# Score sums of a graph attention layer: how the leaky rectifier is split between ScalarE and VectorE, and how the counts are loaded

### What is the reference?

```python
def _L1_gnn_ref(inputs, W, a, edge_index):
    h = inputs * W
    s_src = h @ a[:D]
    s_dst = h @ a[D:]
    score = s_src[src] + s_dst[dst]
    edge_e = jnp.exp(jax.nn.leaky_relu(score, negative_slope=ALPHA))     # ALPHA = 0.2
    e_rowsum = jax.ops.segment_sum(edge_e, src, num_segments=N)
    h_prime = jax.ops.segment_sum(edge_e[:, None] * h[dst], src, num_segments=N)
    h_prime = h_prime / e_rowsum[:, None]
    return jax.nn.elu(h_prime)

x = _layernorm(x + _L1_gnn_ref(x, L1_gnn_W, L1_gnn_a, edge_index), axis=-1)
```

### Which lines change?

The exponent max(s,0)*0.8 + 0.2*s with s = s_src + s_dst is split otherwise. The term 0.2 s_src, which is the same for all weights of a src node and so cancels in the division by their sum, is no longer added. `z` becomes relu(s_src + s_dst), and the exponential takes 0.8 as its scale. ScalarE computes the rectifier of the first part of the columns, VectorE that of the second part, as one tensor_scalar (add, max). The counts are loaded in two DMAs for each block, one for each part, and each waits only for its own part to be free. Semaphores are kept by part, and the order in the loops changes.

```diff
--- before.py
+++ after.py
@@ -1517,7 +1517,7 @@
                 then(nc.vector.tensor_tensor(sq[:, :, :], k["val"][:, :, 0:F],
                                              a2row[:, :].unsqueeze(1).to_broadcast([P, NBK, F]), ALU.mult))
                 then(nc.vector.tensor_reduce(sd[:, :], sq[:, :, :], AX.X, ALU.add))
-                then(nc.vector.tensor_scalar(k["sdst"][:, 0, :], sd[:, :], 0.8, None, ALU.mult))
+                then(nc.vector.tensor_copy(k["sdst"][:, 0, :], sd[:, :]))
                 then(nc.vector.tensor_scalar(k["sdst"][:, 1, :], sd[:, :], 0.2, None, ALU.mult))
 
             @block.tensor
@@ -1549,19 +1549,21 @@
         w_ = sb("ss_w", [P, 2, NP])
         val = sb("ss_val", [P, 2, W65])
         acc = ps("ss_acc", [P, 7, BANK])
-        loaded, relued, added, exped, val_ready, summed = (
-            [sem(f"ss_{x}{s}") for s in range(2)]
-            for x in ("loaded", "relued", "added", "exped", "val_ready", "summed"))
-        weighed = [[sem(f"ss_weighed{s}_{c}") for c in range(2)] for s in range(2)]
+        val_ready, summed = ([sem(f"ss_{x}{s}") for s in range(2)] for x in ("val_ready", "summed"))
+        loaded, bent, exped, weighed = ([[sem(f"ss_{x}{s}_{c}") for c in range(2)] for s in range(2)]
+                                        for x in ("loaded", "bent", "exped", "weighed"))
         waited = sem("ss_waited")
         done = sem("ss_done")
         with nc.Block() as block:
             @block.sync
             def _(sp):
                 def load(h, s):
+                    rows = bass.ds((2 * h + s) * P, P)
                     for c in range(2):
+                        cs = columns(c)
                         sp.wait_ge(weighed[s][c], h)
-                    sp.dma_start(cnt[:, s, :], d["counts"][bass.ds((2 * h + s) * P, P), :]).then_inc(loaded[s], 16)
+                        sp.sem_inc(waited, 1)
+                        sp.dma_start(cnt[:, s, cs], d["counts"][rows, cs]).then_inc(loaded[s][c], 16)
                 over_blocks(sp, load)
 
             @block.gpsimd
@@ -1575,58 +1577,54 @@
             @block.scalar
             def _(act):
 
-                def relu(h, s, c):
-                    cs = columns(c)
-                    act.wait_ge(weighed[s][c], h)
-
+                def bend(h, s):
+                    cs = columns(0)
+                    act.wait_ge(weighed[s][0], h)
                     act.sem_inc(waited, 1)
-                    nc.scalar.activation(z[:, s, cs], k["toprow"][:, cs], ACT.Relu, scale=0.8,
-                                         bias=k["sdst"][:, 0, bass.ds(2 * h + s, 1)]).then_inc(relued[s], 1)
+                    nc.scalar.activation(z[:, s, cs], k["toprow"][:, cs], ACT.Relu,
+                                         bias=k["sdst"][:, 0, bass.ds(2 * h + s, 1)]).then_inc(bent[s][0], 1)
 
                 def exp(h, s, c):
                     cs = columns(c)
-                    act.wait_ge(added[s], 2 * h + c + 1)
+                    act.wait_ge(bent[s][c], h + 1)
                     act.sem_inc(waited, 1)
-                    nc.scalar.activation(z[:, s, cs], z[:, s, cs], ACT.Exp,
-                                         bias=k["sdst"][:, 1, bass.ds(2 * h + s, 1)]).then_inc(exped[s], 1)
-                for c in range(2):
-                    relu(0, 0, c)
+                    nc.scalar.activation(z[:, s, cs], z[:, s, cs], ACT.Exp, scale=0.8,
+                                         bias=k["sdst"][:, 1, bass.ds(2 * h + s, 1)]).then_inc(exped[s][c], 1)
+                bend(0, 0)
                 with act.Fori(0, NBK // 2) as h:
                     for s in range(2):
-                        for c in range(2):
-                            relu(h + s, 1 - s, c)
-                            exp(h, s, c)
-                for c in range(2):
-                    exp(NBK // 2, 0, c)
+                        exp(h, s, 0)
+                        bend(h + s, 1 - s)
+                        exp(h, s, 1)
+                exp(NBK // 2, 0, 0)
+                exp(NBK // 2, 0, 1)
                 act.wait_ge(done, 1)
                 for i, (a, w) in enumerate(SPANS):
                     nc.scalar.copy(k["sums"][0:W65, a:a + w], acc[0:W65, i, 0:w])
 
             @block.vector
             def _(dve):
-                def add(h, s, c):
-                    cs = columns(c)
-                    dve.wait_ge(relued[s], 2 * h + c + 1)
-                    nc.vector.scalar_tensor_tensor(out=z[:, s, cs], in0=k["toprow"][:, cs], scalar=0.2, in1=z[:, s, cs],
-                                                   op0=ALU.mult, op1=ALU.add).then_inc(added[s], 1)
+                def bend(h, s):
+                    cs = columns(1)
+                    dve.wait_ge(weighed[s][1], h)
+                    nc.vector.tensor_scalar(z[:, s, cs], k["toprow"][:, cs], k["sdst"][:, 0, bass.ds(2 * h + s, 1)], 0.0,
+                                            ALU.add, ALU.max).then_inc(bent[s][1], 1)
 
                 def weigh(h, s, c):
                     cs = columns(c)
-                    dve.wait_ge(exped[s], 2 * h + c + 1)
-                    dve.wait_ge(loaded[s], 16 * h + 16)
+                    dve.wait_ge(exped[s][c], h + 1)
+                    dve.wait_ge(loaded[s][c], 16 * h + 16)
                     dve.wait_ge(summed[s], 2 * h)
-
                     nc.vector.scalar_tensor_tensor(out=w_[:, s, cs], in0=z[:, s, cs], scalar=3e38, in1=cnt[:, s, cs],
                                                    op0=ALU.min, op1=ALU.mult).then_inc(weighed[s][c], 1)
-                for c in range(2):
-                    add(0, 0, c)
+                bend(0, 0)
                 with dve.Fori(0, NBK // 2) as h:
                     for s in range(2):
-                        for c in range(2):
-                            add(h + s, 1 - s, c)
-                            weigh(h, s, c)
-                for c in range(2):
-                    weigh(NBK // 2, 0, c)
+                        weigh(h, s, 0)
+                        bend(h + s, 1 - s)
+                        weigh(h, s, 1)
+                weigh(NBK // 2, 0, 0)
+                weigh(NBK // 2, 0, 1)
 
             @block.tensor
             def _(pe):
```

### What does the profiler show before the change?

How to read it: one execution, slowest core, us unless ns; L and a number is a source line. 1 busy time by engine, 2 the same in 40 slices (tenths; PEclk the granted TensorE clock), 3 DMA queues, 4 the chain that set the end, 5 groups by cost and what they waited for, 6 DMA issues and landing times. The chain is left out here.

```text
span 2949.4 us, 37096 instructions
## 1 busy us (share of the span) xinstructions
PE 1851.5 (63%) x7042; PEld 1039.3 (35%) x7043; DVE 2135.1 (72%) x3760; ACT 1819.6 (62%) x2345; POOL 1009.8 (34%) x985
## 2 busy tenths in 40 slices
PE   3466665487876676378556666666666666640746
PEld 1243443333333222122234344434444344420746
DVE  4698896699996787579827677777777777756334
ACT  0077777388886444189647787888888788850010
POOL 1001010000000011032137777777777777753000
PEclk8688887577665899589867777787777777865868
DMA  2044544135443999056326666666666666640716
GB/s 88 23 167 150 181 162 174 45 139 190 172 180 124 377 371 360 1 195 230 131 84 190 191 191 194 202 198 202 193 196 201 189 197 200 202 136 18 281 66 224
DMA packets 303359, 517.07 MB, mean 175 GB/s; under 512 B 40978, under 2 KB 239458, under 8 KB 290458
## 3 DMA queue, kind: packets, MB, share of 16 engines
q1 hardware_dynamic: 269402, 421.04, 41.0%
q0 software_dynamic: 26720, 54.65, 7.8%
q10 hardware_dynamic: 7200, 40.96, 3.6%
HBM read 282.58 MB, written 236.39 MB: 176 GB/s over the span
## 5 line engine op out<-in xcount | busy, mean ns | idle before, releaser
L1814 POOL DMA_INDIRECT es_got<-w,es_idx x808 | 842.5, 1043 | 340.5 <-issue 331.6
L1950 PE MATMUL en_pv<-en_sq,avg 128*128 128x512 f32 x202 | 179.2, 984 | 349.1 <-ACT en_sq L2057 349.1
L1411 PE MATMUL acc<-src_hot,dst_hot 128*128 128x401 f16 x1008 | 229.6, 394 | 131.2 <-DVE src_hot L1383 101.9
L1383 DVE TENSOR_SCALAR src_hot<-iota,col_key 128x400 f16<-128x400 f16 x1008 | 248.9, 327 | 0.0
L812 PE MATMUL pd_dn<-hT,pd_lhs 66*128 66x512 f32 (+1 forms) x350 | 211.8, 778 | 32.8 <-DVE pd_top L915 27.5
L1411 PEld LDWEIGHTS acc<-src_hot,dst_hot 128*128 128x128 f16 x1008 | 148.8, 150 | 212.2 <-issue 192.1
L2085 ACT COPY es_rows<-es_rp 128x512 f32<-128x512 f32 x202 | 118.2, 585 | 150.9 <-PE es_rp L1932 148.6
L2014 DVE TENSOR_TENSOR es_lg<-es_dn,es_w2p 128x512 f32<-128x512 f32 x101 | 69.5, 688 | 188.7 <-PE es_w2p L1906 184.0
L1068 PE MATMUL ns_acc<-ns_w,ns_val 128*65 128x512 f32 (+1 forms) x350 | 160.2, 609 | 66.7 <-DVE ns_w L1028 66.7
L1950 PEld LDWEIGHTS en_pv<-en_sq,avg 128*128 128x128 f32 x202 | 40.3, 249 | 368.1 <-issue 355.1
L1068 PE MATMUL ss_acc<-ss_w,ss_val 128*65 128x512 f32 (+1 forms) x350 | 146.0, 564 | 37.3 <-DVE ss_w L1619 24.6
(11 more groups left out here) (500 smaller groups left out, 4668.7 us busy)
## 6 DMA issues: line engine op xcount, KB each, us to landing
rows<-es_rows SPq DMA_DIRECT2D x202, 256.0 KB, 2.7
counts_part<-cbuf SPq DMA_DIRECT2D x50, 800.0 KB, 3.7
near<-pd_out SPq DMA_DIRECT2D x25, 1600.0 KB, 6.2
ns_near<-near SPq DMA_DIRECT2D x25, 1600.0 KB, 9.8
ns_cnt<-counts_part SPq DMA_DIRECT2D x25, 1600.0 KB, 6.7
ss_cnt<-counts_part SPq DMA_DIRECT2D x25, 1600.0 KB, 6.7
n_ct<-turned ACTq DMA_DIRECT2D x50, 800.0 KB, 6.1
lg_plane<-es_lg SPq DMA_DIRECT2D x101, 256.0 KB
```

Source lines behind the costliest of these rows:

```text
L1383: TS(src_hot[:, s, i, 0:PART].unsqueeze(1), k["iota16"][:, 0:PART].unsqueeze(1), k["col_key"][:, bass.ds(BATCH * b + i, 1)], None, ALU.is_ ...
L1411: last = nc.tensor.matmul(flat[:, bass.ds(places[i], PART + 1)], dst_hot[:, s, :, i], src_hot[:, s, i, 0:PART + 1], start=False, stop=Fals ...
L1814: pool.indirect_dma_start(got[:, s, t, half * 2 * F:(half + 1) * 2 * F], None, d["w23"], bass.IndirectOffsetOnAxis(ap=idx[:, s, half, t:t ...
L1950: nc.tensor.matmul(pv[:, :], avg[:, :], sq[:, :], start=True, stop=True).then_inc(var, 1)
```

### How long did it take before?

| | before |
|---|---|
| time, median of 3 runs | 2952.64 us (2951.35 to 2956.76) |
| span of the profiled execution | 2949.4 us |
| PE (TensorE matmul) busy | 1851.5 us (63%) |
| DVE (VectorE) busy | 2135.1 us (72%) |
| ACT (ScalarE) busy | 1819.6 us (62%) |
| POOL (GpSimd) busy | 1009.8 us (34%) |
| first start of a `score_sums` activation, last matmul start into `ss_acc` of a block | 1259.1 us, 1449.2 us |

### What was expected?

The prediction took VectorE at 6.98 us a block as the bound, passing to TensorE, closely followed by ScalarE and loads, at 5.7; 25 blocks save 32 us, so 2952.6 - 32 = 2920.6 us, range 2907 to 2939.

### What happened to the run time?

Change in run time: -1.7%.

The kernel after takes 2899.9 us (median of 4 runs, 2897.3 to 2915.6) against 2953.4 us before (2951.4 to 2956.8). The ratio is 0.983, with a 95% interval of 0.981 to 0.986, a saving of 41 to 57 us. Ratios go by the fast runs: one slower run, of 2948.8 us, is left out of the ratio of the kernel with one load for each block.

What follows compares the result with a forecast made beforehand.

Steps and rivals of the forecast that it cites:

- VectorE set the pace before: Score-sum stage: VectorE, busy all of 20 us, sets 6.98 us a block; 25 blocks make 174.5 of the stage's 190 us.
- one column per 0.96 ns: VectorE's new tensor_scalar: 744 ns for 1008 columns was called less than this rate allows; 1.1 us estimated for 1664.
- TensorE becomes the limit, with ScalarE close behind: Stage after the change: TensorE needs perhaps 5.4 us a block back to back, ScalarE about 5.2, VectorE about 4.5.
- 5.7 us a block: Pace expected in the stage after the change, where TensorE, ScalarE and the loads meet, in place of 6.98.
- The term, 25 times the gain of a block: Saving in the stage: 25 x (6.98 - 5.7) = 32 us, all of it on the path.
- Start and drain (15 us) stay: The stage's start and drain, 15 us, were expected to remain unchanged.
- The likeliest time: Whole kernel: 2952.6 - 32 = 2920.6 us, predicted as 2921.
- the best case: Stage at 5.4 us a block and less stall at its start: whole kernel about 2907 us.
- the loads' throughput, 4.8 us a block: DMA in the stage, at a share of 0.69, needs about 4.8 us a block.
- The way to the other side: TensorE, waiting in other gaps, gets half the clock: 10.8 us a block, about 3048 us; chance of slower 0.05.

### Why was the prediction right in direction and too small in size?

**The main cause.** The stage of the score sums went from 190.1 to 141.4 us, because its pace went from 6.98 us a block, set by VectorE, to 5.38, set by TensorE, and because a stall of about 8 us early in the stage was lost with it. From first rectifier to first matmul the stage needs 2.7 us less (9.7 to 7.0), and from first to last matmul 46.0 less (180.4 to 134.4). Of the 46.0, about 9.1 come with GpSimd's copies of `val` (with them taken out of the loop of the kernel before, first to last matmul took 171.3): 8.2 are VectorE's one long wait and 1 is the 0.04 us by which the copies lengthened each block. The other 36.9 are the pace.

**VectorE set the pace before: right, with ScalarE closer behind than it looks.** VectorE was busy for all of a 20 us stretch. But with the adds dropped, the loads split and all rectifiers left on ScalarE, the pace only went to 6.8 us a block: ScalarE was less than 0.2 us behind, so that both had to be relieved. The new tensor_scalar over 1664 columns took 1.08 us, where 1.1 had been estimated from one over 1008 columns (744 ns); the add of the same width had taken 1.89. (The "one column per 0.96 ns" beside that estimate stands in no row; the 1.1 follows from the 744 ns without it.) The Trainium skill, in "VectorE: DVE Perf Modes", section "Mode 2×_2P — use both read ports for one tensor", says that an f32 tensor_scalar from SBUF to SBUF runs at two elements a cycle while a tensor_tensor does not; by the clock on that page, 0.96 GHz, 1664 columns would be 0.87 us and a fixed part, an estimate. The traces agree: from 1008 to 1664 columns the time grew by 0.51 ns a column, where two elements a cycle at 0.96 GHz make 0.52.

**TensorE becomes the limit, with ScalarE close behind: right, and shown.** After the change TensorE was busy 20.00 of 20 us. With one of seven banks of matmuls left out it stopped being the limit, the pace fell to ScalarE's 5.22 us a block, and the stage to 136.2 us.

**5.7 us a block: too slow, the first step that missed.** The forecast worked out 5.4 us a block for matmuls back to back and then added 0.3, because four engines of nearly equal load were expected to disturb each other. They did not: TensorE ran from first to last matmul without a wait of over 0.1 us, at 5.38. That two buffers between any two engines, and a VectorE free for a tenth of the time, are what kept it fed is likely but was not tested. The term, 25 times the gain of a block, would have been 40 us at 5.38 in place of 32; 36.9 of them show between first and last matmul, where there are only 24 steps from block to block, the last of them short in the kernel before, and the matmuls of the last block took the same 5.3 us in both.

**"Start and drain (15 us) stay": wrong, the larger miss.** These 15 us were what is left of 190 when 25 periods of 6.98 are taken away. They were taken for fixed costs, but after the change the same remainder, 141.4 less 25 times 5.38, is 6.9 us. The likeliest time had no term for this; only the best case had one, of about 6 us, as "less stall at the start". What went was the stall and some of the start. A GpSimd copy of 65 columns needs 0.24 us beside an idle VectorE; one of them took 18.6 us in the kernel before, during eleven VectorE instructions without a pause. TensorE waited 12.6 us for it and VectorE then 8.2 us for TensorE, which went on at half its clock for the first 4.8 us (granted clock 0.53 from 1295 to 1300 us, 7 matmuls; in the next 5 us 1.00 and 15 matmuls). A second trace of the kernel before, and one with only the loads split, show such a copy again (19.4 us) and the same wait of TensorE (12.6 us). With the copies taken out of the loop the stage took 180.9 us in place of 190.1. After the change VectorE has pauses, and the longest copy takes 1.9 us; that the pauses are the reason wasn't tested by itself. The 2.7 us at the start were not foreseen either: the first exponential no longer follows three rectifier passes of ScalarE and an add.

**The three parts of the change need each other.** Split loads alone leave the stage at 189.3 us. Split loads and the dropped adds, with all rectifiers on ScalarE, give 174.7 us and a kernel of 2931.9 us: ScalarE, with four activations a block, is busy 19.97 of 20 us. Moving the late columns' rectifier to VectorE brings the other 33.3 us, but in full only with the split: with all but the split, that is with one load for each block, the stage takes 159.2 us and the kernel 2920.2, since VectorE waits 23.7 us for loads that land 7.0 us after they are issued. The forecast had no price for the split. It compared the loads' throughput, 4.8 us a block, with the period, and not their latency with the time that a buffer is free.

**The way to the other side did not come.** The forecast gave a chance to TensorE getting half the clock when its gaps change: after the change the granted clock was 1.00 from 1259 us to 1390. It went the other way: half the clock had been granted in the kernel before, around TensorE's 12.6 us pause. That cost some 2.4 of VectorE's 8.2 us (an estimate, half of the 4.8 us run at the lower level), and a second trace bears it out: there 3.0 us were run at the lower level, 1.8 less, and VectorE's wait was 7.3 us, 0.9 less.

**What is left.** 2920.6 was forecast; 4.9 us more of pace, 9.1 with the copies and 2.7 of start make about 2904, which is also 0.983 times the time before. The median of 2899.9 lies 4 us below, within the scatter of the stages ahead, which end between 1248.2 and 1259.1 us in the eight traces of this study.

**What stays open.** Why the copy is kept out for over 18 us once in the stage, while later copies of the same kernel get through in 2.0 us beside a VectorE just as busy, isn't shown; nor is that it is the SBUF port. The Trainium skill, "SBUF — State Buffer", section "Who interferes with whom", says that a VectorE instruction with two SBUF inputs contends with a GpSimd instruction that reads SBUF. VectorE's adds and weighings are such instructions, and the traces agree in that the median copy takes 2.0 us beside a VectorE without pauses and 0.24 us when VectorE has only two weighings a block. In the kernel after the median is 1.0 us.

### What carries over to other kernels?

When one engine sets the pace of a double-buffered loop, work out for every other engine its busy time per pass, run back to back: the longest is the next pace to expect, and here it was reached without loss (5.38 us) once the loads were released by parts. Compare also the time from issue to landing of each load with the time that its buffer is free at the new period: here the split of the loads was worth nothing at 6.98 us a block and 17.8 us over the stage at 5.38. When two engines are nearly equal, relieving one gains little. What is left of a stage after pace times passes is not a fixed cost until the trace shows what it was: look for a single long wait in it, and for the granted clock behind that wait.

### What did the runs show that was not expected?

- A GpSimd copy of 128x65 f32 took 0.24 us beside a resting VectorE, 2.0 us (median) beside one working without a pause on instructions with two SBUF inputs, and once in each of three such traces 18.6 to 19.4 us.
- After a pause of 12.6 us TensorE ran its first matmuls, for 3.0 to 4.8 us in three traces, at half the clock: 7 matmuls in 5 us at a granted clock of 0.53, then 15 at 1.00.
- TensorE ran f32 matmuls for 134 us without a pause at a granted clock of 1.00.
- The f32 tensor_scalar with a per-partition scalar ran at 1.08 us for 1664 columns, against 1.89 us for an operation with two tensor inputs.
